# Gate and up projections by Strassen's seven products on pairs of blocks

**Trace summary.** How to read it: one execution, slowest core, us unless ns; L and a number is a source line. 1 busy time by engine, 2 the same in 40 slices (tenths; PEclk the granted TensorE clock), 3 DMA queues, 4 the chain that set the end, 5 groups by cost and what they waited for, 6 DMA issues and landing times.

```text
span 2057.4 us, 28858 instructions; the slowest of 8 cores (2044.5 to 2057.4 us)
## 1 busy us (share of the span) xinstructions
PE 1977.7 (96%) x10500; PEld 977.1 (47%) x10500; DVE 751.3 (37%) x1736; ACT 575.5 (28%) x803; POOL 149.8 (7%) x218
## 2 busy tenths in 40 slices
PE   4899999999889999999999999999999999999998
PEld 2456666666434444444444444444444444444443
DVE  5786666666428822111211212121112103030316
ACT  3452889888862210101001010101010000000004
POOL 0000000000000011111110111011111000000000
PEclk9999999999999999999999999999999999999999
DMA  9531331110524254434434443443444544444457
GB/s 212 149 108 22 59 66 22 22 22 22 103 63 162 105 103 82 71 73 82 82 66 79 82 75 69 82 82 69 75 82 79 99 79 73 81 72 81 72 115 274
DMA packets 39802, 175.85 MB, mean 85 GB/s; under 512 B 4561, under 2 KB 4945, under 8 KB 32881
## 3 DMA queue, kind: packets, MB, share of 16 engines
q0 software_dynamic: 30592, 121.71, 33.9%
q1 hardware_dynamic: 9074, 52.29, 7.3%
HBM read 278.84 MB, written 16.78 MB: 144 GB/s over the span
## 4 chain that ended last, share of the span: by engine, by line
PE 85%; DVE 4%; ACT 4%; issue 3%; DMA 3%; DVEq 0%; POOL 0%; ACTq 0%; SPq 0%; POOLq 0%
PE ps L652 21%; PE ps L642 21%; PE ps L675 21%; PE ps L612 5%; PE ps L574 4%; PE ps L554 4%; ACT slab L804 3%; PE ps L490 3%; PE ps L439 3%; PE ps L426 2%; DMA slab<-wv_p 1%; DMA slab<-xb 1%; DMA slab<-wk_p 1%; ACT ps L812 1%; PE ps L414 0%
## 5 line engine op out<-in xcount | busy, mean ns | idle before, releaser
L652 PE MATMUL ps<-slab 128*128 128x512 bf16 x2048 | 462.9, 379 | 0.0
L642 PE MATMUL ps<-slab 128*128 128x512 bf16 x2048 | 462.9, 379 | 0.0
L675 PE MATMUL ps<-slab 128*128 128x512 bf16 x2048 | 444.0, 380 | 2.0 <-DVE slab L1080 2.0
L1135 DVE SCALAR_TENSOR_TENSOR slab<-ps,slab 128x512 bf16<-128x512 f32 x128 | 96.1, 751 | 701.4 <-PE ps L652 700.2
L675 PEld LDWEIGHTS ps<-slab 128*128 128x128 bf16 x2048 | 200.8, 98 | 245.2 <-issue 4.8
L652 PEld LDWEIGHTS ps<-slab 128*128 128x128 bf16 x2048 | 200.3, 98 | 241.4
L642 PEld LDWEIGHTS ps<-slab 128*128 128x128 bf16 x2048 | 200.4, 98 | 241.4
L860 ACT ACTIVATE slab<-ps,slab 128x512 bf16<-128x512 f32 x128 | 88.0, 687 | 782.8 <-PE ps L642 782.8
L804 ACT ACTIVATE slab<-ps 128x1024 bf16<-128x1024 f32 (+1 forms) x288 | 272.7, 976 | 36.3 <-PE ps L554 31.3
L1080 DVE TENSOR_SCALAR slab<-slab 128x2048 bf16<-128x2048 bf16 x192 | 126.1, 690 | 276.0 <-DMA slab<-wd_p 266.4
L554 PE MATMUL ps<-slab 65*128 65x512 bf16 (+7 forms) x768 | 169.0, 322 | 16.9 <-ACT slab L804 16.4
(11 more groups left out here) (93 smaller groups left out, 1060.3 us busy)
## 6 DMA issues: line engine op xcount, KB each, us to landing
slab<-wg_p POOLq DMA_DIRECT2D x64, 512.0 KB, 5.7
slab<-wu_p POOLq DMA_DIRECT2D x64, 512.0 KB, 7.2
slab<-wd_p POOLq DMA_DIRECT2D x64, 512.0 KB, 5.2
slab<-xb SPq DMA_DIRECT2D x16, 1024.0 KB, 6.8
slab<-wq_p POOLq DMA_DIRECT2D x8, 1024.0 KB, 8.5
slab<-wo_p POOLq DMA_DIRECT2D x4, 2048.0 KB, 25.3
slab<-xown SPq DMA_DIRECT2D x8, 1024.0 KB, 7.0
x2scr<-slab SPq DMA_DIRECT2D x8, 1024.0 KB, 4.7
```

Source lines behind the costliest of these rows:

```text
L642: ins = e.matmul(bank(c, hf * 4 + ib % 2), c.wg[ib % WS][:, dm * 128:(dm + 1) * 128], c.ln3[:, dm * 1024 + hf * 512:dm * 1024 + (hf + 1) * ...
L652: ins = e.matmul(bank(c, hf * 4 + 2 + ib % 2), c.wu[ib % WS][:, dm * 128:(dm + 1) * 128], c.ln3[:, dm * 1024 + hf * 512:dm * 1024 + (hf + ...
L675: return e.matmul(bank(c, DBANK[tt]), c.hdn[:, ic * 1024 + tt * 128:ic * 1024 + (tt + 1) * 128], c.wd[(hq * 16 + ic // 4) % DS][:, (ic % 4 ...
L1135: e.scalar_tensor_tensor(out=c.hdn[:, ib * 1024 + hf * 512:ib * 1024 + (hf + 1) * 512], in0=bank(c, hf * 4 + 2 + ib % 2), scalar=c.usc_s[: ...
```

**Timings so far.**

| what | before |
| --- | --- |
| time, median of 3 (range) | 2053.84 us (2053.33 to 2057.67) |
| the profiled execution: time, span | 2059.09 us, 2057.4 us |
| TensorE matmul busy | 1977.7 us (96%) |
| VectorE, ScalarE, GpSimd busy | 751.3 us, 575.5 us, 149.8 us |
| granted TensorE clock, lowest and highest core | 0.989, 0.994 |
| gate matmuls (L642), busy and idle before | 462.9 us, 0.0 us |
| up matmuls (L652), busy and idle before | 462.9 us, 0.0 us |
| down matmuls (L675), busy and idle before | 444.0 us, 2.0 us |

**Task.**

```python
# x: 4 x 2048 x 2048, 32 heads of 64, 8 key/value heads, causal; I = 8192
x = x + layernorm(attention(layernorm(x)) @ wo)
z = layernorm(x)
g = z @ ((gate_w - 128) * gate_scale[:, None]).T      # 2048 -> 8192
u = z @ ((up_w - 128) * up_scale[:, None]).T          # 2048 -> 8192
x = x + layernorm((silu(g) * u) @ ((down_w - 128) * down_scale[:, None]).T)
```

**Change tried.** Blocks 0 and 1 of gate and up stay as they were. The other 62 blocks of each are taken in pairs: 62 groups, gate and up in turn. In a group, a 2x2 grid of weights (two hidden blocks by two halves of the model dimension) meets a 2x2 grid of rows (two halves of the model dimension by two halves of the rows), with seven products of 8 matmuls in place of eight. VectorE makes three sums of the rows once, turns `ln3` into differences and negatives in place, and makes five sums of weights for each group (`prep`). ScalarE takes the 128 off and copies five partial states of three PSUM banks to SBUF while later products go on adding to the same banks. GpSimd makes three sums of the copies (`sums`), VectorE the last two with the banks (`results`). Groups alternate between two sets of banks. SBUF holds 40 of the 64 hidden blocks in their slots; the first 24 are stored to HBM in six parts of 1 MB and loaded back for the end of each pass of the down projection, whose order of blocks is turned accordingly.

```diff
+NGRP = 62
+WB = 3
+HS = 40
+NSP = (NIB - HS) // 4
+PRODUCTS = {1: ("u", "S1", "E1"), 2: ("t", "S2", "-B11"), 3: ("t", "A11", "B12-B22"),
+            4: ("e", "A22", "B21-B11"), 5: ("e", "S5", "-B22"), 6: ("t", "S6", "E2"),
+            7: ("u", "S7", "E3")}
+ORDER = [3, 4, 1, 2, 5, 7, 6]
+COPIES = [3, 4, 1, 2, 5]
+ORDER0 = [4, 1, 7, 3, 5, 2, 6]
+COPIES0 = [4, 1, 3, 5, 2]
+AFTER = {2: 3, 5: 4, 7: 1, 6: 2}
...
+        c.esum = [vb((32 + 8 * i) * KB, 4096) for i in range(3)]
+        c.hslot = vb(56 * KB, HS * 1024)
+        c.wc = [vb((160 + 4 * i) * KB, 2048) for i in range(4)]
+        wbase = [176, 136, 160]
+        c.wraw = [[vb((b + 4 * i) * KB, 2048) for i in range(2)] for b in wbase]
+        c.wsum = [[vb((b + 8 + 2 * i) * KB, 1024) for i in range(3)] for b in wbase]
+        c.gs = [vb((152 + i) * KB, 512) for i in range(4)]
+        c.cp = [dict(zip((4, 5, 3, 2, 1), [vf(a * KB, 512) for a in places]))
+                for places in ((150, 156, 158, 174, 190), (192, 194, 196, 198, 200))]
+        c.hback = vb(0, NSP * 4096)
...
+def hblock(c, ib):
+    k = ib if ib < HS else ib - HS
+    return c.hslot[:, k * 1024:(k + 1) * 1024]
+def hdown(c, ib):
+    return c.hback[:, ib * 1024:(ib + 1) * 1024] if ib < 4 * NSP else hblock(c, ib)
+def order(n):
+    return ORDER if n else ORDER0
+def copies(n):
+    return COPIES if n else COPIES0
+def chain_bank(n, name):
+    return 4 * (n % 2) + "etu".index(name)
+RESULTS = [(1, 0, 2), (0, 1, 3), (0, 0, 4), (1, 1, 1)]
...
+    for k in range(NSP):
+        e.wait_ge(s.h_done, 8 * (k + 1))
+        e.dma_start(out=c.hscr[k], in_=c.hslot[:, k * 4096:(k + 1) * 4096]).then_inc(s.hs_st[k], 16)
+    e.wait_ge(s.prod, 7 * NGRP)
+    for k in range(NSP):
+        e.wait_ge(s.hs_st[k], 16)
+        e.dma_start(out=c.hback[:, k * 4096:(k + 1) * 4096], in_=c.hscr[k]).then_inc(s.hr_in, 16)
...
+    def group_load(n):
+        w = c.wg_p if n % 2 == 0 else c.wu_p
+        for k in range(2):
+            e.dma_start(out=c.wraw[n % WB][k], in_=w[2 + 2 * (n // 2) + k]).then_inc(s.w_in[n % WB], 16)
...
+    def sums(n):
+        cp, at = c.cp[n % 2], copies(n)
+        e.wait_ge(s.copied, 5 * n + 1 + max(at.index(3), at.index(4)))
+        own.inc(e.tensor_tensor(out=cp[3], in0=cp[3], in1=cp[4], op=OP.add))
+        e.wait_ge(s.copied, 5 * n + 1 + at.index(2))
+        own.wait()
+        e.tensor_tensor(out=cp[2], in0=cp[3], in1=cp[2], op=OP.subtract).then_inc(s.c_pool, 1)
+        e.wait_ge(s.copied, 5 * n + 1 + at.index(5))
+        e.wait_ge(s.c_pool, 2 * n + 1)
+        e.tensor_tensor(out=cp[3], in0=cp[3], in1=cp[5], op=OP.subtract).then_inc(s.c_pool, 1)
+    def down_load(gi):
+        e.dma_start(out=c.wd[gi % DS], in_=c.wd_p[gi // 16, ICG[gi % 16]]).then_inc(s.wd_in[gi % DS], 16)
+    for n in range(NGRP):
+        if n == 0:
+            e.wait_ge(s.u_mm, 4)
         else:
-            e.wait_ge(s.d_mm, gi - DS + 1 - (gi - DS) // 16)
-        e.dma_start(out=c.wd[gi % DS], in_=c.wd_p[gi // 16, gi % 16]).then_inc(s.wd_in[gi % DS], 16)
+            e.wait_ge(s.prod, 7 * n)
+        if n + 2 < NGRP:
+            group_load(n + 2)
+        else:
+            for gi in range(3):
+                down_load(3 * (n + 2 - NGRP) + gi)
+        sums(n)
...
+    def weight(n, name):
+        a, b = c.wraw[n % WB]
+        return {"A11": a[:, 0:1024], "S7": a[:, 1024:2048], "S6": b[:, 0:1024], "A22": b[:, 1024:2048],
+                "S1": c.wsum[n % WB][0], "S2": c.wsum[n % WB][1], "S5": c.wsum[n % WB][2]}[name]
+    def tokens(name, k):
+        if name in ("E1", "E2", "E3"):
+            return c.esum[int(name[1]) - 1][:, k * 512:(k + 1) * 512]
+        row, col = {"-B11": (0, 0), "B12-B22": (0, 1), "B21-B11": (1, 0), "-B22": (1, 1)}[name]
+        return c.ln3[:, (8 * row + k) * 1024 + col * 512:(8 * row + k) * 1024 + (col + 1) * 512]
+    for n in range(NGRP):
+        e.wait_ge(s.w_prep, n + 1)
+        if n < 2:
+            e.wait_ge(s.silu_done, 2 + 2 * n)
+            e.wait_ge(s.h_done, 2 + 2 * n)
+            e.wait_ge(s.b_rdy, 5 if n == 0 else 7)
+        else:
+            e.wait_ge(s.copied, 5 * (n - 2) + 5)
+            e.wait_ge(s.c_dve, 2 * (n - 2) + 2)
+        for m in order(n):
+            name, wn, tn = PRODUCTS[m]
+            if m in AFTER:
+                e.wait_ge(s.copied, 5 * n + 1 + copies(n).index(AFTER[m]))
+            if n == 0 and m in (3, 5):
+                e.wait_ge(s.b_rdy, 6 if m == 3 else 7)
+            for k in range(8):
+                ins = e.matmul(bank(c, chain_bank(n, name)), weight(n, wn)[:, k * 128:(k + 1) * 128],
+                               tokens(tn, k), start=(k == 0 and m not in AFTER), stop=(k == 7),
+                               skip_group_check=True)
+            ins.then_inc(s.prod, 1)
...
+            if hq == 0 and tt == 0:
+                e.wait_ge(s.copied, 5 * (NGRP - 2) + 5)
+                e.wait_ge(s.c_dve, 2 * (NGRP - 2) + 2)
+            elif hq == 0 and tt == 5:
+                e.wait_ge(s.copied, 5 * NGRP)
+                e.wait_ge(s.c_dve, 2 * NGRP)
+            elif hq > 0:
...
+            if hq == 0 and i == 1:
+                e.wait_ge(s.h_done, 2 * NIB)
+            if hq == 0 and i == 16 - NSP:
+                e.wait_ge(s.hr_in, 16 * NSP)
...
+    def zero(n):
+        e.wait_ge(s.w_in[n % WB], 32 * (n // WB + 1))
+        for w in c.wraw[n % WB]:
+            e.activation(out=w, in_=w, func=ACT.Identity, bias=c.zpv, scale=1.0).then_inc(s.w_z, 1)
+    def copy(n, k):
+        m = copies(n)[k]
+        e.wait_ge(s.prod, 7 * n + 1 + order(n).index(m))
+        if n >= 2 and k == 0:
+            e.wait_ge(s.silu_done if n % 2 == 0 else s.h_done, 4 * (n // 2) + 4)
+        e.copy(out=c.cp[n % 2][m], in_=bank(c, chain_bank(n, PRODUCTS[m][0]))).then_inc(s.copied, 1)
+    def silu(q, k):
+        n = 2 * (q - 1)
+        blk, hf, m = RESULTS[k]
+        e.wait_ge(s.c_pool if k < 2 else s.c_dve, 2 * n + 1 + k % 2)
+        e.wait_ge(s.h_done, 4 * (q - 1) + k + 1)
+        ib = 2 * q + blk
+        e.activation(out=c.gs[k], in_=c.cp[0][m], func=ACT.Silu, bias=0.0,
+                     scale=c.gsc_s[:, ib:ib + 1]).then_inc(s.silu_done, 1)
...
+    for n in range(NGRP):
+        q = 1 + (n - 1) // 2
+        copy(n, 0)
+        copy(n, 1)
+        if n % 2:
+            silu(q, 0)
+            silu(q, 1)
+        copy(n, 2)
+        if n % 2:
+            silu(q, 2)
+            silu(q, 3)
+        copy(n, 3)
+        copy(n, 4)
+        if n + 2 < NGRP:
+            zero(n + 2)
...
+    def token_sum(k, x, y):
+        e.tensor_tensor(out=c.esum[k].rearrange("p (d o) -> p d o", d=8), in0=quarter(*x), in1=quarter(*y),
+                        op=OP.add).then_inc(s.b_rdy, 1)
+    def prep(n):
+        a, b = c.wraw[n % WB]
+        a11, a12, a21, a22 = a[:, 0:1024], a[:, 1024:2048], b[:, 0:1024], b[:, 1024:2048]
+        s1, s2, s5 = c.wsum[n % WB]
+        e.wait_ge(s.w_z, 2 * n + 2)
+        e.tensor_tensor(out=s1, in0=a11, in1=a22, op=OP.add)
+        e.tensor_tensor(out=s2, in0=a21, in1=a22, op=OP.add)
+        own.inc(e.tensor_tensor(out=s5, in0=a11, in1=a12, op=OP.add))
+        own.wait()
+        e.tensor_tensor(out=a12, in0=a12, in1=a22, op=OP.subtract)
+        e.tensor_tensor(out=a21, in0=a21, in1=a11, op=OP.subtract).then_inc(s.w_prep, 1)
+    def results(n):
+        cp, at = c.cp[n % 2], copies(n)
+        e.wait_ge(s.copied, 5 * n + 1 + at.index(5))
+        e.wait_ge(s.c_pool, 2 * n + 1)
+        e.wait_ge(s.prod, 7 * n + 1 + order(n).index(7))
+        e.tensor_tensor(out=cp[4], in0=bank(c, chain_bank(n, "u")), in1=cp[5], op=OP.add).then_inc(s.c_dve, 1)
+        e.wait_ge(s.prod, 7 * n + 1 + order(n).index(6))
+        e.tensor_tensor(out=cp[1], in0=bank(c, chain_bank(n, "t")), in1=cp[1], op=OP.add).then_inc(s.c_dve, 1)
+        if n % 2:
+            q = 1 + n // 2
+            for k, (blk, hf, m) in enumerate(RESULTS):
+                ib = 2 * q + blk
+                e.wait_ge(s.c_pool if k < 2 else s.c_dve, 2 * n + 1 + k % 2)
+                e.wait_ge(s.silu_done, 4 * q + k + 1)
+                if ib >= HS:
+                    e.wait_ge(s.hs_st[(ib - HS) // 4], 16)
+                e.scalar_tensor_tensor(out=hblock(c, ib)[:, hf * 512:(hf + 1) * 512], in0=cp[m],
+                                       scalar=c.usc_s[:, ib:ib + 1], in1=c.gs[k],
+                                       op0=OP.mult, op1=OP.mult).then_inc(s.h_done, 1)
...
+    token_sum(0, (0, 0), (1, 1))
+    token_sum(2, (1, 0), (1, 1))
+    hidden(1)
+    token_sum(1, (0, 0), (0, 1))
+    prep(0)
+    hidden(2)
+    e.wait_ge(s.u_mm, 2)
+    e.wait_ge(s.b_rdy, 3)
+    e.tensor_tensor(out=quarter(1, 0), in0=quarter(1, 0), in1=quarter(0, 0), op=OP.subtract).then_inc(s.b_rdy, 1)
+    e.wait_ge(s.b_rdy, 4)
+    e.tensor_scalar(out=quarter(0, 0), in0=quarter(0, 0), scalar1=-1.0, scalar2=None, op0=OP.mult).then_inc(s.b_rdy, 1)
+    hidden(3)
+    e.wait_ge(s.u_mm, 4)
```

(165 more changed lines are left out.)

9 lines of the change are left out of this document (5 added, 4 removed).

**Outcome.** Run time went down by 4.6%.

The kernel took 1960.96 us, median of 4 runs (1959.12 to 1962.75), against 2053.59 us of the kernel before beside it (2052.83 to 2057.67): a ratio of 0.9539, 95% interval 0.9511 to 0.9568. That is 92.6 us less, where 101 us had been forecast.

The account below looks back on a forecast made before the run. The prediction took TensorE to bound the kernel where the change acts, its matmuls following without a gap. From 2054 us it took 107 for matmuls left out and added 6 for the seams: 1953 us, range 1943 to 1985.

Parts of the forecast that it names:

- The products: Gate and up stage: 8 of 64 matmuls fewer in each of 62 groups, 0.216 us each, saving 107 us on the path.
- The other engines: Per group of 12.1 us: ScalarE 8.1 us, VectorE 6.5 or a little over, GpSimd's three sums fitting at up to 3 each.
- The strongest way to the other side: In the groups: GpSimd's sums and VectorE delay each other, making the ring 14.5 us a group, not 13.8; about 2096 us.
- The seams: Added time at the start, in the first group's waits and in more waits between shorter chains: 6 us in all.
- the start of the groups: Row changes in place, some 12 us of VectorE mostly under the first blocks, and two first-group waits of about 1 us.
- shorter chains: TensorE's matmul chains in the groups: more waits between them, counted within the 6 us in all.
- the store and reload of 6 MB: Hidden blocks to HBM and back: lie under matmuls, the reload wanted about 69 us after it starts.
- a late load: Weight load in the groups: a delay of some us only moves ScalarE's pass into the next group, weight sums still ready.

**Why the prediction was right on the products and 8 us short.**

**The products: right.** Forecast was that 62 groups of 56 matmuls in place of 64, at 0.216 us each, save 107 us on the path, since TensorE bounds the stage. Gate and up together went from 885.7 to 780.7 us, 105.0 us less. This is the main cause of the gain, and two runs show it from both sides: with 8 matmuls put back into 60 groups, into a bank nobody reads, the groups took 855.0 us in place of 751.4 (103.6 more; 60 x 8 x 0.216 is 103.7), and the kernel 2061.63; with seven matmuls taken out of 61 groups they took 660.0 (91.4 less, where 61 x 7 x 0.216 is 92.2).

**The other engines: right, with room.** Forecast was 8.1 us of ScalarE and about 6.5 of VectorE a group against 12.1 of TensorE. ScalarE's weight pass was 2.00 us each, not 1.87, and GpSimd's sums 1.26 to 1.68 us. In the changed kernel ScalarE was busy 7.8 us a group and VectorE 6.4 (core 7, 464.2 and 382.4 of 720 us). With groups cut to 10.6 us TensorE was still busy for all of a 390 us stretch and ScalarE for 284. The strongest way to the other side, a ring of copies, sums, loads and weight passes at 14.5 us, did not come.

**The seams: the term that failed.** The prediction gave 6 us to the start of the groups and to shorter chains, and called the store and reload of 6 MB hidden under the matmuls. The start cost 2.1 us (105.0 saved in place of 107.1; two waits of 0.82 us in the first group are most of it), so that part was too dear, and shorter chains cost nothing to be seen. What failed is the other part, a term put at nothing. The transfers were not hidden. The reloads themselves were in time, as forecast (wanted some 69 us after the first was issued; the last landed 36.2 us after its own issue), but what stood behind or beside the transfers was not:

- The reloads stand ahead of the down projection's scales on one queue. The scales landed 41.4 us after issue, 9.3 before the change. VectorE waits for them ahead of the weights that come next in its program, so TensorE stood still for 3.6 to 4.6 us on every core and then ran at half clock for some 5.5 us on the slowest. With the scales issued first the kernel took 1953.9 us, 7 less, and the down stage 443.5 in place of 449.4. The rival, that the reload fills the DMA engines and so makes the next down weight late, falls: they were as full with the scales first (a share of 1.02 against 0.98) and TensorE did not wait there, and the weight it waited for had landed by 1514.1 us, while it stood still at 1535.6.
- The first stores slow a weight load that was issued just ahead: it landed after 13.2 us, where 6.9 is the median, and TensorE waited 1.6 to 2.8 us once or twice on three of the eight cores (core 4 lost 3.9 us of its stage: a wait of 2.05, then half clock). The prediction had looked at a late load and let it pass, as ScalarE's pass over the weights would only move into the next group with the sums of weights still ready. It left out the copies of banks, which stand behind that pass in ScalarE's program: they came late, and TensorE waited for them. With two stores left out the wait moved to the third store, and the time stayed at 1961.49 us. Of two neighbouring cores only the one that began its products later waited, in all ten pairs with a wait (by 0.5 to 4.9 us, in the three kernels with full groups of 56 matmuls), so the neighbour's transfers may share in it; that is not shown. That no store at all would save 4 us for the slowest core is argued from the stages (755.3 to 756.4 against 751.4), not shown.

On a core without late loads the sum closes: 105.0 saved, 6.8 given back in the down stage, 98 left. The metric shows 92.6; the rest is argued from one execution, in which the slowest cores were one with late loads and a down stage of 454.5 us (core 6, 1959.1 us) and one that came late out of the stages before (core 3, 1958.8 us, began gate at 715.1 us, the others at 707.0 to 709.7). The forecast of 1953 us is about what the kernel takes with the scales issued first (1953.9), but that is partly luck: late loads, which the forecast did not have, cost the slowest core 7.2 us there, about as much as the 6 us it gave to the seams.

The Trainium skill, "DMA: Bandwidth & Descriptors", section "Queues, rings and completion order", says that a DMA engine consumes a ring's descriptors in order and takes turns between the queues that have work. The trace agrees on both halves: the scales came last of their queue, after 41.4 us, while the down weights issued on GpSimd's queue in the same stretch landed after 12.5 to 19.4 us, later than the 6.1 us of afterwards but ahead of the scales.

**What to carry to other kernels.**

Where one engine is busy without a gap, taking work from it pays by the count of its instructions, even if it costs the other engines much more (ScalarE's busy time rose from 575.5 to 976.8 us here): check that each of them fits into the new, shorter group. A large transfer that is itself not wanted for long is not free: look at what is issued behind it on the same queue, and at what the waiting engine's program has behind that wait; here a reorder of two statements was worth 7 us. A wait of TensorE can cost more than its length, as it may run at half clock after it: among the products a wait of 2.05 us cost 3.9.

**What the runs showed of the hardware.**

On core 6 TensorE stood idle for 4.59 us in the down projection. After that its weight loads came 0.43 us apart in place of 0.216 for 5.5 us; the granted clock from 1536 to 1546 us was 0.67 on average, and 1.00 on either side. That is the lower of its two levels, 1.2 GHz, for part of the stretch. The 13 matmuls in it cost about 13 x 0.21 = 2.7 us beyond the wait. After the shorter waits among the products it went both ways: on core 4 the mean clock was 0.72 from 784 to 790 us, behind a wait of 2.05 us, but on cores 0 and 6 it stayed at 1.00 behind waits of 1.63 to 2.79 us. The two stretches, core 6 and core 4 (length, TensorE, its weight loads, VectorE, ScalarE, GpSimd; granted clock, DMA share, GB/s):

```profile
1536.00:1546.00 10.00, 5.59 (x13) 2.05 (x15) 5.00 (x8) 0.00 (x0) 0.53 (x1) 0.67 0.69 148
784.00:790.00 6.00, 5.33 (x17) 2.12 (x18) 4.26 (x5) 4.42 (x9) 2.68 (x2) 0.72 0.46 89
```

From 760 to 1480 us, among the products, the mean granted clock was 1.00 on all eight cores, while five of them ran matmuls without a break.

GpSimd's sums and VectorE's weight sums, both from SBUF to SBUF, delay each other where they overlap. Four lines of core 7's timeline:

```profile
767.71 2.10 POOL L467 TENSOR_TENSOR slab<-slab 128x512 f32<-128x512 f32 x1 [2.63 <-ACT slab L1006]
767.99 0.69 DVE L1315 TENSOR_TENSOR slab<-slab 128x1024 bf16<-128x1024 bf16 x1
768.78 1.57 DVE L1317 TENSOR_TENSOR slab<-slab 128x1024 bf16<-128x1024 bf16 x1
770.28 0.68 DVE L1318 TENSOR_TENSOR slab<-slab 128x1024 bf16<-128x1024 bf16 x1
```

GpSimd's first sum takes 2.10 us and the weight sum that starts meanwhile (L1317) 1.57. In a group where they do not overlap (core 6 near 1220 us) they take 1.27 and 0.69. The Trainium skill, "SBUF — State Buffer", section "SBUF: two separate sides", says that the two share a pair of ports as an exclusive lock, also for a VectorE instruction with two inputs in SBUF against a GpSimd one that reads SBUF, and that the later one waits the whole instruction out. The trace agrees that each waits, 0.8 and 0.9 us; on the order it is less plain, since L1315 starts after GpSimd's sum by the profile and is not slowed, and spans on GpSimd are rough. In this kernel it costs nothing to be seen, as both have room and TensorE did not wait in such groups.
